# Expert units by expert, then batch; one split of the weights for two units; all final norms at the end; bulk transfers in later steps

### What does this kernel compute?

```python
x = L0_attn_x
x = _layernorm(x + _L0_attn_ref(x, ...))     # k, q, v, beta, g; S_t = S_{t-1} + k_t (beta_t (v_t - k_t^T S_{t-1}))^T
x = _layernorm(x + _L0_ffn_ref(x, ...))

# in _L0_ffn_ref: B = 2, s = 2048, h = 128, F = 448, E = 8, K = 2, capacity = 640
dispatch = jnp.einsum('bsm,bsec->ebcm', hidden_states, dispatch_mask)
h1 = jnp.einsum('ebcm,emh->ebch', dispatch, w1)
h3 = jnp.einsum('ebcm,emh->ebch', dispatch, w3)
expert_out = jnp.einsum('ebch,ehm->ebcm', jax.nn.silu(h1) * h3, w2)
final = jnp.einsum('ebcm,bsec->bsm', expert_out, combine_mask)
```

### What does the change do?

Units are numbered 2e + batch in place of 8 * batch + e, in the order of the slots in memory as well. An expert's weights are loaded and split once, one half in each of the two units of the expert before. The five result tiles of a unit lie three in one bank and two in another, `down` signals after the third and the fifth, ScalarE signals after each scaled tile, and GpSimd's transfer of a tile waits for that tile. GpSimd's wait for the transfers of the unit before is gone; a unit waits for the transfers of the unit of the same batch. The norms between the units are gone: all 32 tiles are loaded, normed and stored after the units, four at a time, batch 0 as soon as its transfers are done. In the attention stage, the last three chunks of xT go out in SyncE's steps 1, 3 and 6, the two halves of xk in steps 2 and 5 (all were ahead of step 0), and the zeros in ScalarE's steps 4 to 6, four in a step at four places (they were in steps 2 to 4, five in a row).

```diff
-            for k in range(1, XT_CHUNKS):
-                load_xT(k)
...
+                if p in (1, 3, 6):
+                    load_xT(1 + (1, 3, 6).index(p))
+                if p in (2, 5):
+                    load_xk(p // 5)
                 at(send_blocks, p)
...
+            for n in range(4):
+                load_slots(n, n % 2)
             with sp.Fori(0, E // 2 - 1) as i:
-                for par in range(2):
-                    load_unit(2 * i + par + 2, 2 * i + par + 2, par)
...
+                for we in (1, 0):
+                    e = 2 * i + 2 - we
+                    load_slots(2 * e + 2, 0)
+                    load_weights(e + 1, 1 - we)
+                    load_slots(2 * e + 3, 1)
+
+            rows_ = x1_d[0:NT * P, :].rearrange("(t p) d -> p t d", p=P)
+            for g in range(NT // LG):
+                if g % (NP // LG) == 0:
+                    sp.wait_ge(y_back[g // (NP // LG)], 16 * CT * E)
+                sp.dma_start(rows_l[:, tiles_of(g), :], rows_[:, tiles_of(g), :]).then_inc(rows_ld[g], 16)
...
@@ tensor: down
-                    if i == 4 and ahead:
+                    if i == YT and ahead:
                         pe.wait_ge(xl_ready, 2 * n + 3)
                     for c in range(FC + 1):
-                        last = mm(ps[:, YB + i // 4, P * (i % 4):P * (i % 4) + P], hb[:, par, c, P * i:P * i + P],
-                                  w2s[:, par, c, :], start=(c == 0), stop=(c == FC))
-                last.then_inc(y_mm, 1)
+                        last = mm(result_at(i), hb[:, par, c, P * i:P * i + P], w2s[:, we, c, :],
+                                  start=(c == 0), stop=(c == FC))
+                    if i in (YT - 1, CT - 1):
+                        last.then_inc(y_mm, 1)
...
@@ scalar
-                if 2 <= p < 4:
-                    for k in range((p - 2) * XS_ZEROS // 2, (p - 1) * XS_ZEROS // 2):
-                        act.dma_start(xs_d[k * 8 * P:(k + 1) * 8 * P, :].rearrange("(p r) d -> p (r d)", p=P),
-                                      zeros[:]).then_inc(xs_zero, 16)
...
+                clear(p, 0)
                 at(queries_out, p - 5, 1)
                 at(outputs_out, p - 6)
+                clear(p, 1)
...
+            def unit(e, we, par, ahead=True):
+                n = 2 * e + par
                 for s in range(8):
                     gate(n, s)
-                    if ahead and s in (2, 5):
-                        w_high(n + 1, 1 - par, s // 3)
+                    if ahead and s == 5:
+                        w_high(e + 1, 1 - we, par)
+                if ahead or par == 0:
+                    turn(n + 1, 1 - par)
+                y_out(n, par)
...
@@ gpsimd: send_back
                 pool.wait_ge(row_ready, n + 1)
-                pool.wait_ge(ye_ready, n + 1)
 
                 wait(pool, y_back[par], CT * (8 * n - 8 * par))
-                wait(pool, y_back[1 - par], CT * (8 * n + 8 * par))
-                apart(pool)
                 for i in range(CT):
+                    pool.wait_ge(ye_ready, CT * n + i + 1)
+                    apart(pool)
                     g.indirect_dma_start(out=x1_d[:, :], in_=ye[:, par, i, :], in_offset=None,
                                          out_offset=bass.IndirectOffsetOnAxis(ap=row[:, par, i:i + 1], axis=0),
                                          compute_op=ALU.add).then_inc(y_back[par], 16)
```

More of the change, by code:

```diff
@@ L31 @@
 W = D + 2
-NC = NT // 2
 EPS = 1e-5
@@ L118 @@
 XB, YB, REST = 0, 6, 7
+YT = 3
 def chunks_of(s):
@@ L408, in build @@
         y_back = [sem("y_back0"), sem("y_back1")]
[L410 to L416, removed]
+        rows_ld = [sem(f"rows_ld{g}") for g in range(NT // LG)]
         var_ready = sem("var_ready")
@@ L424, in tiles_of, with result_at @@
             return slice(LG * g, LG * g + LG)
+        def result_at(i):
+            return ps[:, YB, P * i:P * i + P] if i < YT else ps[:, REST, P * (i - YT):P * (i - YT) + P]
         block = ctx.enter_context(nc.Block())
@@ L447, in _, with load_xk @@
                 sp.dma_start(nw[h * DV:(h + 1) * DV, :], norm_w.rearrange("(d o) -> d o", o=1)).then_inc(w_ld, 16)
-            for k in range(1, XT_CHUNKS):
-                load_xT(k)
             x_rows = x.rearrange("(b t p) d -> p b t d", b=B, p=P)
-            for k in range(2):
+            def load_xk(k):
                 half = slice(k * NP // 2, (k + 1) * NP // 2)
@@ L501, in _, with load_weights @@
                 at(store_x1, p - 5)
+                if p in (1, 3, 6):
+                    load_xT(1 + (1, 3, 6).index(p))
+                if p in (2, 5):
+                    load_xk(p // 5)
                 at(send_blocks, p)
             xs_n = xs_d[0:ROWS, :].rearrange("(n p i) d -> n p i d", p=P, i=CT)
[L506 to L514, removed]
+            def load_weights(e, we):
+                wait(sp, wl_ready, 2 * (e - 1))
+                sp.dma_start(w13[:, we].rearrange("p k f -> p (k f)"),
+                             w13_in[bass.ds(e, 1)].rearrange("o p f -> p (o f)")).then_inc(ew_ld[we], 16)
+                wait(sp, y_mm, 4 * (e - 1))
+                sp.dma_start(w2s[:, we, 0:FC], w2[bass.ds(e, 1), 0:FC * P].rearrange("o (c p) d -> p (o c) d", p=P)
+                             ).then_inc(w2_ld[we], 16)
+                sp.dma_start(w2s[FT:P, we, FC], w2[bass.ds(e, 1), FC * P:F].rearrange("o p d -> p (o d)")
+                             ).then_inc(w2_ld[we], 16)
             def load_slots(n, par):
@@ L519, in load_slots @@
                 sp.dma_start(xe[:, par], xs_n[bass.ds(n, 1)].rearrange("o p i d -> p (o i) d")).then_inc(xe_ld[par], 16)
[L521 to L536, removed]
+            load_weights(0, 0)
+            load_weights(1, 1)
             sp.wait_ge(scat[0], 64 * (NP // 2))
@@ L551, in _ @@
[L551 to L563, removed]
@@ L574, in _ @@
+            rows_ = x1_d[0:NT * P, :].rearrange("(t p) d -> p t d", p=P)
[3 more added lines that the diff above has]
+                sp.dma_start(rows_l[:, tiles_of(g), :], rows_[:, tiles_of(g), :]).then_inc(rows_ld[g], 16)
+            for g in range(NT // LG):
                 sp.wait_ge(last_ready, g + 1)
-                sp.dma_start(out[S:2 * S, :].rearrange("(t p) d -> p t d", p=P)[:, tiles_of(g), :],
+                sp.dma_start(out.rearrange("(t p) d -> p t d", p=P)[:, tiles_of(g), :],
@@ L576, in _ @@
                              rows_l[:, tiles_of(g), :]).then_inc(last_st, 16)
-            for par in range(2):
-                sp.wait_ge(out_st[par], 16 * NC // 4)
-            sp.wait_ge(last_st, 16 * NP // LG)
+            sp.wait_ge(last_st, 16 * NT // LG)
         @block.tensor
@@ L866, in flip, with hidden @@
                 last.then_inc(xeT_mm, 1)
-            def hidden(n, par):
-                pe.wait_ge(wl_ready, 2 * n + 2)
+            def hidden(n, e, we, par):
+                pe.wait_ge(wl_ready, 2 * e + 2)
                 pe.wait_ge(xl_ready, 2 * n + 2)
-                wh = w13h[:, par].rearrange("p k f -> p (k f)")
-                wl = w13l[:, par].rearrange("p k f -> p (k f)")
+                wh = w13h[:, we].rearrange("p k f -> p (k f)")
+                wl = w13l[:, we].rearrange("p k f -> p (k f)")
                 for s in range(8):
@@ L890, in hidden, with down @@
                     last.then_inc(h_mm, 1)
-            def down(n, par, ahead=True):
+            def down(n, e, we, par, ahead=True):
                 pe.wait_ge(h_ready, 8 * n + 4)
-                pe.wait_ge(w2_ld[par], 2 * (8 * n + 16 - 8 * par))
-                wait(pe, ye_ready, n)
+                pe.wait_ge(w2_ld[we], 2 * (8 * e + 16 - 8 * we))
+                wait(pe, ye_ready, CT * n)
                 for i in range(CT):
@@ L898, in down @@
                         pe.wait_ge(h_ready, 8 * n + 8)
-                    if i == 4 and ahead:
+                    if i == YT and ahead:
                         pe.wait_ge(xl_ready, 2 * n + 3)
                     for c in range(FC + 1):
-                        last = mm(ps[:, YB + i // 4, P * (i % 4):P * (i % 4) + P], hb[:, par, c, P * i:P * i + P],
-                                  w2s[:, par, c, :], start=(c == 0), stop=(c == FC))
-                last.then_inc(y_mm, 1)
+                        last = mm(result_at(i), hb[:, par, c, P * i:P * i + P], w2s[:, we, c, :],
+                                  start=(c == 0), stop=(c == FC))
+                    if i in (YT - 1, CT - 1):
+                        last.then_inc(y_mm, 1)
             pe.wait_ge(slot_ready, NP)
[L908 to L911, removed]
+            def unit(e, we, par, ahead=True):
+                n = 2 * e + par
+                hidden(n, e, we, par)
+                if ahead:
+                    flip(n + 1, 1 - par)
+                down(n, e, we, par, ahead)
             flip(0, 0)
-            for par in range(2):
-                unit(par, par)
-            with pe.Fori(1, B * E // 2 - 1) as i:
+            for e in range(2):
                 for par in range(2):
```

(167 more changed lines are left out.)

43 lines of the change are left out of this document (6 added, 37 removed).

### Where does the old version spend its time?

The page is one execution under the profiler, slowest core; times in us unless marked ns, Lnnn a source line. Parts: engine busy times, 40 slices in busy tenths (PEclk is TensorE's granted clock), DMA queues, the critical chain, the costliest instruction groups (busy, mean ns, idle before and its releaser), DMA issues.

```text
span 628.1 us, 18849 instructions
## 1 busy us (share of the span) xinstructions
PE 513.5 (82%) x6852; PEld 400.3 (64%) x6852; DVE 349.1 (56%) x1337; ACT 324.6 (52%) x893; POOL 399.4 (64%) x697
## 2 busy tenths in 40 slices
PE   6625999999998999999988950899999979889910
PEld 5303566666655656666555730899999969889810
DVE  4011455877855767666766771556546545666513
ACT  2212467666666667666655540465455434545314
POOL 2036538888888888888888565056657764676760
PEclk9767599999999999999995795799999979999965
DMA  7932222344424444244432337056556464575434
GB/s 213 387 80 45 24 32 30 45 51 52 52 33 47 53 49 51 34 50 51 52 35 31 48 35 168 26 111 137 94 110 137 66 140 99 116 156 97 48 37 142
DMA packets 142173, 51.23 MB, mean 82 GB/s; under 512 B 90000, under 2 KB 135568, under 8 KB 142096
## 3 DMA queue, kind: packets, MB, share of 16 engines
q1 hardware_dynamic: 119776, 35.10, 25.7%
q0 software_dynamic: 20736, 9.51, 17.2%
q10 hardware_dynamic: 1584, 5.59, 2.2%
HBM read 26.63 MB, written 23.55 MB: 80 GB/s over the span
## 4 chain that ended last, share of the span: by engine, by line
POOL 39%; PE 25%; issue 15%; DMA 9%; DVE 5%; SPq 4%; ACT 2%; POOLq 1%; DVEq 0%; ACTq 0%
POOL slots_in L1542 10%; POOL x_store L1573 10%; POOL xs L1529 8%; POOL prod L1528 8%; PE ps L888 7%; PE ps L902 5%; DMA x_store<-xk,row 4%; PE ps L650 2%; DMA a_diag<-A 1%; SPq L454 1%; POOL silu L1549 1%; PE ps L621 1%; DMA inv<-xs 1%; PE ps L643 1%; POOL Vk L1555 1%
## 5 line engine op out<-in xcount | busy, mean ns | idle before, releaser
L1573 POOL DMA_INDIRECT x_store<-xk,row x80 | 127.4, 1592 | 90.1 <-issue 37.5
L1542 POOL DMA_INDIRECT slots_in<-x,slot x64 | 101.0, 1579 | 29.3 <-issue 18.1
L1528 POOL TENSOR_TENSOR prod<-a,xs 64x15 f32<-64x15 f32 (+7 forms) x240 | 70.3, 293 | 70.2 <-DVE xs L1271 52.6
L888 PE MATMUL ps<-xeTh,w13h 128*128 128x320 f32 x224 | 74.9, 334 | 16.2 <-DVE hb L1397 12.4
L1397 DVE TENSOR_TENSOR hb<-ps,hs 128x320 f32<-128x320 f32 (+1 forms) x128 | 61.5, 490 | 31.5 <-ACT hs L1092 26.5
L1529 POOL TENSOR_TENSOR xs<-xs,prod 64x15 f32<-64x15 f32 (+7 forms) x240 | 66.0, 275 | 18.8
L902 PE MATMUL ps<-w2s,hb 128*128 128x128 f32 x640 | 74.1, 275 | 0.0
L902 PEld LDWEIGHTS ps<-w2s,hb 128*128 128x128 f32 x640 | 72.8, 192 | 0.0
L1092 ACT ACTIVATE hs<-ps 128x320 f32<-128x320 f32 (+1 forms) x128 | 54.2, 435 | 35.5 <-PE ps L888 28.6
L888 PE MATMUL ps<-xeTl,w13h 128*128 128x320 f32 x224 | 71.9, 321 | 0.0
L888 PE MATMUL ps<-xeTh,w13l 128*128 128x320 f32 x224 | 71.9, 321 | 0.0
(11 more groups left out here) (194 smaller groups left out, 1036.1 us busy)
## 6 DMA issues: line engine op xcount, KB each, us to landing
w<-w_in SPq DMA_DIRECT2D x16, 448.0 KB
slots_in<-zeros ACTq DMA_DIRECT2D x10, 520.0 KB, 7.6
xe<-slots_in SPq DMA_DIRECT2D x16, 325.0 KB
w2s<-w SPq DMA_DIRECT2D x16, 192.0 KB
xTs<-xT SPq DMA_DIRECT2D x4, 512.0 KB, 6.3
xk<-x SPq DMA_DIRECT2D x4, 512.0 KB, 11.2
a_diag<-A SPq DMA_DIRECT2D x64, 32.0 KB, 1.9
inv<-xs SPq DMA_DIRECT2D x16, 128.0 KB
```

Of the source, the lines that this page charges most:

```text
L888: last = mm(ps[:, HB[fill % 5], 0:HALF], w_[:, P * c:P * c + P], x_[:, par, cols], start=(t == 0), stop=(t == 2))
L1528: link(g.tensor_tensor(pr_, bc(a16[:, j + 1:, j], 2, j + 1), bc(xs[:, 0, j, 0:j + 1], 1, m), ALU.mult))
L1542: g.indirect_dma_start(out=xs_d[:, :], out_offset=bass.IndirectOffsetOnAxis(ap=to, axis=0), in_=x1[:, p % 2, j, k, :], in_offset=None, com ...
L1573: g.indirect_dma_start(out=x1_d[:, :], in_=ye[:, par, i, :], in_offset=None, out_offset=bass.IndirectOffsetOnAxis(ap=row[:, par, i:i + 1], ...
```

### What were the times without the change?

| | before |
|---|---|
| time, median of 3 runs | 623.93 us (621.72 to 628.77) |
| time of the profiled execution | 630.3 us |
| span in the profile | 628.1 us |
| TensorE busy | 513.5 us (82%) |
| VectorE busy | 349.1 us (56%) |
| ScalarE busy | 324.6 us (52%) |
| GpSimd busy | 399.4 us (64%) |
| `x_store<-xk,row` (GpSimd's indirect transfers of results) | 80, 127.4 us busy, 1592 ns each |
| `a_diag<-A`, median from issue to landing | 1.9 us |
| `slots_in<-zeros`, median from issue to landing | 7.6 us |

### Faster or slower?

Change in run time: -6.6%.

| | before | after |
|---|---|---|
| time, median | 622.93 us (621.72 to 628.77, 4 runs) | 586.25 us (582.05 to 591.85, 4 runs) |
| time of the profiled execution | 630.3 us | 586.65 us |
| span in the profile | 628.1 us | 584.9 us |

The ratio of the times is 0.9345, with a 95% interval of 0.929 to 0.9399. The change makes the kernel faster by 6.5%. One plain caution for all that follows: the profiled execution of before took 630.3 us, over 7 us more than its median, so the 43.2 us between the two spans are more than the 36.7 us between the medians.

A forecast was written before the change was run, and what follows sets the result against it. It took the head as bound by the first tile's way through memory and the expert stage by TensorE's work, plus norms and GpSimd's chain in its second half: 623.9 - 11 - 17 = 596 us, between 586 and 608 in 8 of 10 cases.

The forecast's parts named there:

- Expert stage, forecast 17 us: Expert stage: 15 units at 12.65 us each, 189.8 us, fall to 11.5 each, 172.5 us: 17 us less.
- The reason for the slow second half: Expert stage: batch 0's norms and GpSimd's chain (five transfers, a landing of about 3.3 us) hold units at 12.65 us average.
- Weights at the start of the unit that splits them: Expert stage: the weights' load now comes at the start of that unit and may cost a little of the 17 us.
- Attention stage, forecast 11 us: Head: A copied by 18 us, landing at about 21 in place of 35.4; 14 us less, of which 11 taken.
- the 3 us allowed: Head: 11 taken of 14 us, since moved transfers, some 7 MB, run against small transfers of steps 1 to 6.
- the reason given: Head: ScalarE issues zeros until 19.5 us; A's blocks then queue behind xT, xk and zeros, landing 9.29 us later.
- Tail, forecast about 1 us: Tail: only about 1 us won; a 3.05 us load and batch 1's norms still follow the last landing.
- The strongest way to the other side: Whole kernel: late weights and stretched attention steps give back some 2 us a unit and the head's gain; about 628 us.

### Why was the prediction wrong?

The measured outcome is 586.25 us against 622.93, ratio 0.9345. The prediction was 596 us: the direction was right, the saving was put at 28 us and is 37. The step that failed is the size of the expert stage: the work of a unit was read too long, and a wait that held every unit was not in the sum.

**Main cause.** Most of the saving lies in the stage of the 16 units, 22.8 us from the first to the last matmul of the downs (194.2 to 171.4), and it has two parts. Moving only the norms to the end of the kernel before took 11.2 us out of the stage (to 183.0) and brought the time to 612.4 us. Putting only the single signal for five results back into the changed kernel, for ScalarE and for GpSimd, put 10.4 us back (to 181.8) and brought the time to 599.7 us. A third part of the saving, about 11 us, is the attention stage, and there the zeros: with them alone put back in their early steps, the time was 594.6 us, 8.4 more, and the first down of the profiled execution began 13.5 us later (this execution took 5.4 us more than the median).

**Expert stage, forecast 17 us, measured 22.8: the failed step.** The prediction took TensorE's busy time, 48.49 of 50 us, for its work, got 11.4 us a unit and allowed 11.5. The work is 11.18 us: 4.47 + 6.17 + 0.55 in the chain after. The surplus is the pipeline. In the flow a product of the hidden layer is recorded with about 309 ns but the next one starts 147 ns after it. Where the flow stops, once in each of before's first units, the last product counts in full and the first one after lasts 0.41 us, as in these lines of before (start, length, idle time before):

```profile
410.63 0.31 PE L888 MATMUL ps<-xeTl,w13h 128*128 128x320 f32 x1
410.77 0.31 PE L888 MATMUL ps<-xeTh,w13l 128*128 128x320 f32 x1
411.34 0.41 PE L888 MATMUL ps<-xeTh,w13h 128*128 128x320 f32 x1 [0.26 <-issue]
```

From start to start that is 0.57 us in place of 0.15, but only 0.26 us of it are shown as idle; the rest, 0.16 us, and 0.10 us in the longer first product are busy time without work. The Trainium skill (Perfetto Trace Analysis, its opening note on judging how close a kernel is to roofline) says that "matmul busy time (the `TensorMatrix` row) is a bad metric, because matmuls are pipelined"; this trace agrees, with 11.4 read off the busy time and 11.18 in the gapless chain. Pieces of the chain before, the down of 4.47 us beside them, would have given the lower number.

**The reason for the slow second half, half right.** The prediction blamed the norms of batch 0 and GpSimd's chain of five transfers and a landing. The norms are 11.2 us, 6.7 of them in one wait: VectorE stood still for 7.02 us before the first norm, and the next down began 18.55 us after the one before it. The chain was real in before's chain of waits, but it was one of two limits: on top of the single signal it cost 0.5 us in the stage, and alone 5.5. What also held every unit was ScalarE, whose five scalings, all after the down, pushed the next unit's gates back (a gate is ScalarE's `silu` of one block of products). The prediction did not have this in its sum at all, though the diff changes the signal. The order by expert and then batch is what lets GpSimd's wait go: two units in a row now add to rows of different batches.

**Weights at the start of the unit that splits them, may cost a little: no cost, but near.** After the change TensorE is busy for all of the 167.1 us between the first down and the last. With the split also after the third gate (gate 2), ScalarE waited 9.6 us over the stage for the same loads and the stage grew by 13 us, to 184.4; the two nearer executions of that kernel took 598.35 and 599.66 us.

**Attention stage, forecast 11 us.** The size holds: with the head of before, the first down began at 397.9 us in the kernel with only the norms moved and at 404.2 in the profiled one; with the changed head it began between 385.5 and 388.2 in six kernels. Its items were both too small. The blocks of A landed at 16.95 us, not 21, since the products were ready at 13.3 and not at 16.6 (the timeline's products up to 16.6 were already the next tile's). Before, they landed at 35.4, and ScalarE was not the last to hold them: A was copied by 20.66 us, but SyncE was still busy issuing xk and one transfer of 4 KB.

```profile
17.52 5.28 SPq L475 DMA_DIRECT2D den_store<-eb  x1
```

```profile
22.85 4.59 SPq L481 DMA_DIRECT2D a_diag<-A  x4
```

And more than the 3 us allowed were given back: tile 0's inverse came 18.4 us earlier than in the profiled kernel before (38.5, 56.9) and 15.5 earlier than in the one with the norms moved (53.9), but the first down 11. The prediction laid the loss to the moved transfers, which it put at some 7 MB; ten of 520 KB, three of xT and four of xk of 512 KB are nearly 9. Their share of it was not measured. TensorE's clock may have a part: it was granted at 0.60 between 50 and 60 us where it was 1.00 with the loads put back, and no run sets the two apart. Nor does the first down follow the tiles closely: with the same changed head the last tile's inverse came at 328.1 us in the kernel with the single signal and at 335.6 in the change, and the first downs began at 387.1 and 386.7. What the head is worth further down stays open.

**xT and xk were part of the reason given, and carry nothing that can be seen.** With the loads alone put back the kernel took 588.8 us, with an interval that overlaps the change's, and the first down began at 385.3 us.

**Tail, forecast about 1 us and left out of the sum, measured 2.9** (29.7 to 26.8). With GpSimd's wait for the unit before put back it is 29.9, with the single signal 29.7. The last unit's first transfer starts 4.1 us after the start of the last down in the change, 7.4 with the wait, 6.9 with the single signal and 7.5 with both, so it comes sooner only when both are gone.

**The strongest way to the other side did not come.** It needed the weights to come after the split and the attention steps to stretch, up to 628 us. ScalarE's splits waited for a load once, 5.1 us, before the stage began, and the first down came 11 us sooner.

11.0 for the attention stage (397.9 less the middle of the changed heads, 386.9), 22.8 and 2.9 are 36.7 us, as much as the medians differ; it mixes two executions of the old head, so the close fit is in part luck. Against the 28 us of the sum, 5.8 are missing in the expert stage and 2.9 in the tail.

### What carries over to other kernels?

Take an engine's work per step from a stretch of the chain without gaps, or from start-to-start times, not from its busy time: 0.2 us a unit of no work stood in it. Two limits on one loop do not add up: here they cost 5.5 and 10.4 us alone and 10.9 together, so put back each alone and both together before naming a cause. Signalling part of a result early pays when the consumer is an in-order engine with the next step's work behind it: here two signals in place of one were worth 10 us. Ten issues of 520 KB spread over later steps of that same engine were worth another 8 or so.

### What did the runs show of the hardware that was not expected?

Issuing transfers held the issuing engine for long: five issues of 520 KB zeros held ScalarE for 4.28 us with the zeros put back, though xT and xk were no longer ahead of them, and in the kernel before one transfer of 4 KB, behind xk, held SyncE for 5.28 us. The Trainium skill (DMA: Bandwidth & Descriptors, "Issuing engines are not separate DMA queues") says that starting transfers on several engines only saves the sequencer's time, which is usually small beside the transfer. Here that time was 0.86 us an issue, beside a median of 4.8 us from issue to landing, but five in a row stood on the chain, so it counted.

A head that was 5 us faster at tile 0 could be worth nothing one tile later (38.46 against 43.63 us, then 58.60 against 58.80). TensorE's granted clock was back at 1.00 by 60 us in the one and by 50 us in the other; whether that is the cause was not tested.

The same two heads of before reached the first down at 397.9 and 404.2 us: 6 us between two executions of the same attention code, more than some of the effects that were looked for.
